# A two-layer attention and expert kernel: an order of its own for each engine in the second layer, gathers that add, and value products in pairs

## The chip, the cores and the metric

The kernel runs on one core of a Trainium2 chip. The metric is the device time of one execution in microseconds (us), taken as the median of several executions. The core has TensorE (PE, matmuls; PEld is its weight load), VectorE (DVE), ScalarE (ACT), GpSimd (POOL) and SyncE (SP). Each engine takes its own instructions strictly in order, and engines wait for each other with semaphores.

## What is computed

Eight images of 512 tokens with 128 channels pass through two layers. Both layers begin with a layer norm and add the sum of an attention branch and an expert branch to the input. Cut to what matters here:

```
x  = L0_attn_x                              # 8 x 512 x 128
xn = layernorm(x)
x  = x + attn0(xn) + ffn0(xn)               # two softmax attentions (one with relative positions), top 4 of 32 experts
xn = layernorm(x)
x  = x + attn1(xn) + ffn1(xn)

attn1: qk = swish(xn @ Wqk + bqk); q = qk*gamma0 + beta0; k = qk*gamma1 + beta1; v = swish(xn @ Wv + bv)
       a  = 0.5 * (1 + erf((q k^T / S + bias - mu) / (std * sqrt 2))), zero above the diagonal;  a @ v
ffn1:  n = layernorm(xn) * w + b; top 1 of 8 experts, weight sigmoid(logit)
       xn + routed expert of n*weight + shared silu(n @ G) * (n @ U) @ D
```

## The kernel before

The work runs in stages that follow one another: attention of layer 0 (to about 1700 us), the 32 experts of layer 0 on rows sorted by expert (1757 to 1870 us), layer 1 in eight rounds of one image each (1892 to 2247 us), and the 8 experts of layer 1 with the output (to the end).

**Attention.** `attention_steps` puts steps into numbered slots. 64 groups of four heads (`g`), eight per image, take 16 slots each. In a slot TensorE makes one `max` product (L957, plus L960 where the group has relative positions), from which VectorE takes a row maximum (L1387), and one `prob` product (L980, plus L984 to L986), whose exponential ScalarE writes into a ring of eight `probs` buffers (L736). A `pv` step (L997) multiplies four finished buffers by `vext` (values of 8 channels, a one and 7 zeros per head): four heads side by side in four column strips of the array, two records each. `PV = (5, 10, 13, 17)` are the slots of a group's four `pv` steps. `rank` (L1020, L1021) counts tokens per expert, for four token tiles one after the other. Every step of that list is carried out by each engine in the list's order.

**Layer 1.** `layer1_steps` gives one list for all engines, with a period of 30 slots per round. POOL gathers 16 times per round (L658), four expert rows for each of four token tiles, into a buffer `yk`, and VectorE adds the four into `acc_all` (`x1`, L1514). `stats` and `scale` make two norms, with POOL's power (L663) for the root. Then: transposes to `xfT` and `xn1T`, the router and its choice (`top1`), `qk`, `v1l`, `q1`, the count per expert (`rank`, L1114 and L1115), the shared expert (`gate`, `up`, `down`), POOL's weighted copy `xe` (L669, L671), ScalarE's `xes` (L822) and four scatters (L682). `sim` fills `lz`; the error function is made of 1280 columns per row: ScalarE's absolute value, square, Ln and two Exp (L846 to L850), and on VectorE a chain of four Horner steps and two products (L1589 to L1597). On TensorE `attv` first adds half of the column sums of the values with a constant (L1160, eight records) and then the product (L1164); `fin` adds to `acc_all` (L1603). Of two adjacent rounds the error function's end overlaps the next round's beginning.

`MISC1`, `SIDE1` number the uses of two PSUM banks in the order of that list. The SP queue loads all weights; five small loads for layer 1 (`w_l1`, three broadcast rows) are among `LATE_LOADS` at the start.

Of the kernel before, what the change touches and what calls it, by code (L numbers as in the profile page):

```python
# [18 lines left out]
P = 128  # L19
TT = 4  # L20
# [12 lines left out]


KIND = (0, 0, 1, 0, 1, 0, 1, 1)
HEADS_OF = (0, 1, 0, 2, 1, 3, 2, 3)
GROUPS = 2 * NG
LAST_REL, LAST_PLAIN = 5, 7
PV = (5, 10, 13, 17)
# [9 lines left out]
LAP_PLACE = 122 * P  # L49
# [64 lines left out]
def layer1_steps(rounds):  # L114

    slots = {}
    for r in range(rounds):
        for n in range(TT * TOPK):
            slots.setdefault(30 * r - 30 + 3 * n // 2, []).append(("gather", r, n))
        for slot, what in ((0, "x1"), (3, "stats"), (7, "scale"), (9, "xfT"), (9, "xe"), (10, "resid"), (10, "xn1T"),  # L120
                           (12, "router"), (13, "top1"), (14, "qk"), (15, "v1l"), (16, "q1"), (17, "rank"), (17, "gate0"),
                           (18, "gate1"), (18, "xes"), (19, "rows"), (20, "sim"), (22, "up0"), (23, "up1"), (24, "lap0"),
                           (25, "down"), (25, "sign"), (32, "lap1"), (34, "lap2"), (37, "lap3"), (40, "attv"), (43, "fin")):
            slots.setdefault(30 * r + slot, []).append((what, r, 0))
        for n in range(TT):
            slots.setdefault(30 * r + 21 + n, []).append(("scatter", r, n))
    return [step for slot in sorted(slots) for step in slots[slot]]
# [7 lines left out]
def build(nc, io, out):  # L135
    rounds = io["x"].shape[0]
    steps = attention_steps(rounds)
    steps1 = layer1_steps(rounds)
# [6 lines left out]
    MISC1 = order_of(steps1, ("xfT", "router", "rank"))  # L145
    SIDE1 = order_of(steps1, ("xn1T", "v1l"))
# [5 lines left out]
    with ctx:  # L152
# [40 lines left out]
        biasl = sb("biasl", [P, T])  # L193
        w_att = sb("w_att", [P, 2, 3 * P])
        w_o = sb("w_o", [P, 2, P])
        w_l1 = sb("w_l1", [P, 2, P])
# [4 lines left out]
        rows = sb("rows", [P, 7, P])  # L201
        neghalf = sb("neghalf", [P, 2 * TT])
        vext = sb("vext", [P, 2, TT, 4 * HG, 16])
# [9 lines left out]
        rstd = sb("rstd", [P, 2 * TT])  # L213
        tiles_i = sb("tiles_i", [P, TILES0], I32)
# [9 lines left out]
         yk, xn1, z1, xfT, xn1T, qkT, q1T, k1T, _, v1, lz, la, lt, lp, sgn, sg, hm, xe, xes, lg, m81, i81, mask1,  # L224
         base1, sc1, o1, zin1, xinT1, sg1, hm1, hmT1, y1_tm, ends1, past1, width1, expert1_i,
         place1_i, tail1_i, count1, slots1, choice1, slot1f, tokens1, apart1,
         _, prep_t, prep_e, onehot, relc, shift) = region(
            [("u_hi", [P, 2, HG, T], F32R), ("u_lo", [P, 2, HG, T], F32R),
             ("probs", [P, 8, T], F32), ("kmask", [P, 3 * HG, T], F32R), ("qrep", [P, 3, T], F32R),
# [17 lines left out]
            [("yk", [P, 2, TT, TOPK, P], F32),  # L247
             ("xn1", [P, 2, TT, P], F32), ("z1", [P, TT, P], F32), ("xfT", [P, T], F32), ("xn1T", [P, T], F32),
             ("qkT", [P, T], F32), ("q1T", [P, T], F32), ("k1T", [P, T], F32),
             ("weights_place", [P, (E1 + 1) * 6 * P], F32), ("v1", [P, TT, P], F32),  # L250
             ("lz", [P, 10 * P], F32), ("la", [P, 10 * P], F32), ("lt", [P, 10 * P], F32), ("lp", [P, 10 * P], F32),
             ("sgn", [P, 10 * P], F32), ("sg", [P, 2, T], F32), ("hm", [P, 2, T], F32), ("xe", [P, TT, P], F32),
             ("xes", [P, TT, ROW1], F32), ("lg", [P, TT, E1], F32), ("m81", [P, TT, 8], F32), ("i81", [P, TT, 8], U32),
             ("mask1", [P, TT, E1], F32), ("base1", [P, TT, E1], F32),
             ("sc1", [P, TT], F32), ("o1", [P, T], F32),
# [5 lines left out]
             ("count1", [E1, 32], F32),  # L261
             ("slots1", [P, TT], I32), ("choice1", [P, TT], F32), ("slot1f", [P, TT], F32), ("tokens1", [P, TILES1], I32), ("apart1", [P, 4], F32)],
            [("bias_place", [P, LAP_PLACE], F32), ("prep_t", [P, T + P], F32), ("prep_e", [P, T + P], F32),
             ("onehot", [MAX_BUCKETS, T + P], F32), ("relc", [MAX_BUCKETS, 1], F32), ("shift", [P, 2, SHIFTS], F32)])
# [74 lines left out]
        gathered = [sem(f"gathered{i}") for i in range(2)]  # L339
        yk_used = sem("yk_used")  # L340
        var1_ready = sem("var1_ready")
        rstd1_ready = sem("rstd1_ready")
# [5 lines left out]
        fin_full = sem("fin_full")  # L348
# [6 lines left out]
        xe_ready = sem("xe_ready")  # L355
        xes_ready = sem("xes_ready")
        scattered1 = sem("scattered1")
# [6 lines left out]
        erft_ready = sem("erft_ready")  # L364
# [19 lines left out]
        (C_BQ, C_BK, C_GA, C_BA, C_G1, C_B1, C_BQK, C_GM0, C_GM1, C_BE0, C_BE1, C_LW, C_LB, C_Z, C_LN5, C_HALF) = range(16)  # L384
        R_BV, R_BO, R_BV1, R_LW, R_LB, R_G2, R_B2 = range(7)
# [29 lines left out]
        def up_turn(r, j):  # L415
# [12 lines left out]
                      (w_l1[:, 0, :], io["Wqk"]), (w_l1[:, 1, :], io["Wv"]),  # L428
                      (rows[:, R_G2, :], io["ln2_g"].partition_broadcast(P)),
                      (rows[:, R_B2, :], io["ln2_b"].partition_broadcast(P)),  # L430
                      (rows[:, R_BV1, :], io["bv"].partition_broadcast(P)),
                      (rows[:, R_LW, :], io["ln_w"].partition_broadcast(P)),
                      (rows[:, R_LB, :], io["ln_b"].partition_broadcast(P)))
# [6 lines left out]
        def _(sp):  # L440
# [60 lines left out]

            sp.dma_start(gate_up[:, 0:E1, 0:2 * P], io["gate_w"].rearrange("e d i -> d e i")).then_inc(ffn_loaded, 16)
# [40 lines left out]
            for r in range(rounds):  # L543
                sp.dma_start(yk[:, r // 4, r % 4, :, :], ys1[T * r:T * (r + 1), :].rearrange("(t p) c -> p t c", p=P))\
                    .then_inc(gathered1[r], 16)
# [6 lines left out]
        def _(pool):  # L552
# [98 lines left out]
            for what, r, n in steps1:  # L651
                b = r % 2
                if what == "gather":
                    if n == 0:
                        pool.wait_ge(slots_ready, r + 1)
                        if r >= 2:
                            pool.wait_ge(yk_used, r - 1)
# [3 lines left out]
                elif what == "stats":  # L661
                    pool.wait_ge(var1_ready, r + 1)
                    pool.tensor_tensor(rstd[:, :], var[:, :], neghalf[:, :], ALU.pow).then_inc(rstd1_ready, 1)  # L663
                elif what == "xe":

                    pool.wait_ge(z1_ready, r + 1)
                    if r:
                        pool.wait_ge(xes_ready, r)
                    after(pool.tensor_tensor(xe[:, :, :], z1[:, :, :],  # L669
                                             rows[:, R_LW:R_LW + 1, :].to_broadcast([P, TT, P]), ALU.mult))  # L670
                    pool.tensor_tensor(xe[:, :, :], xe[:, :, :],  # L671
                                       rows[:, R_LB:R_LB + 1, :].to_broadcast([P, TT, P]), ALU.add).then_inc(xe_ready, 1)
                elif what == "scatter":
                    if n == 0:
                        if r:
                            pool.wait_ge(scattered1, r * TT * 16)
                        pool.iota(xes[:, :, P:ROW1].bitcast(I32), [[P, TT], [0, ROW1 - P]], base=T * r, channel_multiplier=1)\
                            .then_inc(ids_ready, 1)
# [15 lines left out]
        def _(act):  # L694
# [21 lines left out]
            for step in steps:  # L716
# [13 lines left out]
                elif what == "prob":  # L730
# [3 lines left out]
                    if i >= 8:  # L734
                        act.wait_ge(pv_done, i // 4 - 1)
# [962 lines left out]
```

## Time and profile before

| | |
|---|---|
| median of 3 runs | 2357.82 us (2352.26 to 2362.13) |
| profiled execution | 2358.7 us |
| its span, first to last instruction | 2356.9 us |
| busy in the span: PE, DVE, ACT, POOL | 1952.4, 1372.6, 1080.8, 982.4 us |
| mean granted TensorE clock | 0.926 |

Busy time is the union of an engine's instructions. The time outside the span is 1.8 us. The page's slices of the span show PE busy 9 tenths in most slices up to 1700 us, and 4 to 6 tenths in layer 1. A granted clock of 1.00 is the upper of TensorE's two levels (2.4 GHz), 0.50 the lower (1.2 GHz), and a value between is a mix of both over the stretch.

### The profile page before, as it was taken

Reading aid. Unit: us, or ns where it says so; the run is one execution under the profiler, and the core shown is the slowest. Engines: PE = TensorE matmul, PEld = TensorE weight load, DVE = VectorE, ACT = ScalarE, POOL = GpSimd, SP = SyncE. Lnnn points to the kernel's source line nnn. Section 1 sums busy time; section 2 is a strip of 40 time slices with the busy share of each in tenths; the row PEclk is TensorE's granted clock in tenths of the full one; section 3 lists DMA queues with packets and bytes.
Section 4 is the critical chain, followed back from the end, with each engine's and each line's share of the span. In section 5 each row is a group of like instructions: output and inputs, shape, how many; then the busy total and the mean of one; then the engine's idle time right before and its main releaser. Section 6 shows DMA issues by size and latency. Waiting matters only on the chain.

```text
span 2356.9 us, 29256 instructions
## 1 busy us (share of the span) xinstructions
PE 1952.4 (83%) x9662; PEld 1261.5 (54%) x9662; DVE 1372.6 (58%) x2774; ACT 1080.8 (46%) x1892; POOL 982.4 (42%) x1146
## 2 busy tenths in 40 slices
PE   5999999899999989998998999899828646446475
PEld 3665666466556646655665665566418623233253
DVE  5566756766675666567566656755414455555533
ACT  1454555545455555555554555555503324434411
POOL 4331444335244433525443252544133466665214
PEclk9999999999999999999999999999959857767788
DMA  1000000000000000000000000000237511111023
GB/s 49 1 1 5 1 12 8 5 6 12 8 1 12 8 5 4 12 9 1 12 7 5 3 12 5 1 8 12 73 105 214 167 34 33 32 27 32 12 69 103
DMA packets 89998, 66.24 MB, mean 28 GB/s; under 512 B 11437, under 2 KB 82106, under 8 KB 89850
## 3 DMA queue, kind: packets, MB, share of 16 engines
q1 hardware_dynamic: 72154, 39.25, 5.8%
q0 software_dynamic: 10496, 21.58, 3.1%
q10 hardware_dynamic: 7200, 3.54, 0.5%
q8 instruction: 80, 1.31, 0.2%
q14 instruction: 68, 0.56, 0.1%
HBM read 35.80 MB, written 28.53 MB: 27 GB/s over the span
## 4 chain that ended last, share of the span: by engine, by line
PE 64%; DVE 17%; issue 7%; POOL 4%; SPq 3%; DMA 2%; ACT 2%; POOLq 1%; DVEq 0%; ACTq 0%
PE ring L957 10%; PE acc L997 9%; PE ring L980 8%; PE ring L986 5%; PE ring L985 5%; PE ring L984 5%; PE ring L960 4%; DVE negmax L1387 3%; PE misc L895 2%; DVE rot_a L1378 1%; PE acc L1160 1%; DVE rot_b L1379 1%; SPq L492 1%; PE ring L1135 1%; DMA yk<-ys,slots 1%
## 5 line engine op out<-in xcount | busy, mean ns | idle before, releaser
L1387 DVE TENSOR_REDUCE negmax<-ring 128x1 f32<-128x512 f32 x1024 | 693.7, 688 | 399.9 <-PE ring L957 250.9
L736 ACT ACTIVATE probs<-ring 128x512 f32<-128x512 f32 x1024 | 603.8, 597 | 524.9 <-PE ring L986 384.0
L957 PE MATMUL ring<-kmask,qrep 96*128 96x512 f32 x1024 | 462.1, 451 | 45.2 <-DVE negmax L1387 43.6
L980 PE MATMUL ring<-qrep,kmask 128*128 128x512 f32 x1024 | 416.1, 407 | 10.3 <-ACT probs L736 9.1
L957 PEld LDWEIGHTS ring<-kmask,qrep 96*128 96x128 f32 x1024 | 193.7, 189 | 335.4 <-DVE negmax L1387 191.4
L997 PE MATMUL acc<-probs,vext 128*16 128x512 f32 x2048 | 273.1, 605 | 1.2 <-ACT probs L736 1.2
L563 POOL TENSOR_TENSOR pool_spare<-neghalf 128x1 f32<-128x1 f32 x64 | 12.4, 193 | 571.0 <-ACT krep L729 570.8
L608 POOL TENSOR_TENSOR rot_a<-rot_a,rot_b 128x512 f32<-128x512 f32 x128 | 163.3, 1276 | 200.2 <-DVE rot_b L1379 199.3
L980 PEld LDWEIGHTS ring<-qrep,kmask 128*128 128x128 f32 x1024 | 194.9, 191 | 70.1 <-ACT probs L736 14.1
L613 POOL TENSOR_TENSOR u_lo<-rot_a,u_hi 128x512 fp32r<-128x512 f32 x128 | 164.4, 1284 | 98.0 <-ACT u_hi L741 98.0
L960 PE MATMUL ring<-pos_hi,u_hi 128*128 128x512 f32 x512 | 204.4, 399 | 0.0
L986 PE MATMUL ring<-u_lo,pos_hi 128*128 128x512 f32 x512 | 201.7, 394 | 0.0
L984 PE MATMUL ring<-u_hi,pos_hi 128*128 128x512 f32 x512 | 201.5, 394 | 0.0
L985 PE MATMUL ring<-u_hi,pos_lo 128*128 128x512 f32 x512 | 201.3, 393 | 0.0
L631 POOL DMA_INDIRECT xs<-xk,slots x128 | 128.0, 1000 | 108.0 <-ACT xk L768 70.1
L602 POOL TENSOR_SCALAR kmask<-krep,headmask 128x512 fp32r<-128x512 f32 x256 | 172.8, 691 | 0.0
L658 POOL DMA_INDIRECT yk<-ys,slots x128 | 138.2, 1080 | 44.6 <-issue 35.8
L1097 PE MATMUL misc<-ident,z 128*128 128x128 f32 x32 | 8.9, 434 | 156.4 <-DVE z L1259 156.4
L741 ACT ACTIVATE u_hi<-rot_a 128x512 fp32r<-128x512 f32 x128 | 80.6, 630 | 103.9 <-POOL rot_a L608 103.5
L985 PEld LDWEIGHTS ring<-u_hi,pos_lo 128*128 128x128 f32 x512 | 96.2, 188 | 23.1
L986 PEld LDWEIGHTS ring<-u_lo,pos_hi 128*128 128x128 f32 x512 | 96.1, 188 | 22.3
L1378 DVE TENSOR_TENSOR rot_a<-pair,cos_t 128x512 f32<-128x512 f32 x128 | 87.6, 684 | 35.1 <-PE pair L946 34.6
(292 smaller groups left out, 2882.7 us busy)
## 6 DMA issues: line engine op xcount, KB each, us to landing
ys<-y_tm SPq DMA_DIRECT2D x40, 256.0 KB, 2.7
zin<-xs SPq DMA_DIRECT2D x120, 64.0 KB, 2.1
zin<-xs SPq DMA_DIRECT2D x40, 66.0 KB, 1.9
zin<-xs ACTq DMA_DIRECT2D x40, 64.0 KB, 2.3
xs<-zeros SPq DMA_DIRECT2D x33, 64.0 KB, 1.5
x_in<-in_x SPq DMA_DIRECT2D x8, 256.0 KB, 2.8
xs<-xk,slots POOLq DMA_INDIRECT x128, 2.3
yk<-ys,slots POOLq DMA_INDIRECT x128, 2.6
```

The source lines that it names most:

```text
L602: ins = pool.tensor_scalar(kmask[:, HG * (g % 3) + h, :], krep[:, :], headmask[:, h:h + 1], 1.0, ALU.mult, ALU.mult)
L608: pool.tensor_tensor(rot_a[:, k % 2, :], rot_a[:, k % 2, :], rot_b[:, k % 2, :], ALU.add).then_inc(usum_ready, 1)
L613: pool.tensor_tensor(u_lo[:, u_of(g), n, :], rot_a[:, k % 2, :], u_hi[:, u_of(g), n, :].bitcast(F32), ALU.subtract).then_inc(ulo_ready, 1)
L736: act.activation(probs[:, i % 8, :], ring2[:, i % 2, :], ACT.Exp, scale=float(HD) ** -0.5).then_inc(ring2_free, 1)
L957: ins = pe.matmul(ring1[:, r % 2, :], qrep[0:96, g % 3, t * P:(t + 1) * P], kmask[0:96, HG * (g % 3) + h, :], start=True, stop=not rel(g))
L960: ins = pe.matmul(ring1[:, r % 2, :], u_hi[:, u_of(g), h, t * P:(t + 1) * P], pos_hi[:, :], start=False, stop=True)
L980: ins = pe.matmul(ring2[:, r % 2, :], kmask[:, HG * (g % 3) + h, at_keys], qrep[:, g % 3, :], start=True, stop=not rel(g))
L984: pe.matmul(ring2[:, r % 2, :], pos_hi[:, at_keys], u_hi[:, u, h, :], start=False, stop=False)
L985: pe.matmul(ring2[:, r % 2, :], pos_lo[:, at_keys], u_hi[:, u, h, :], start=False, stop=False)
L986: ins = pe.matmul(ring2[:, r % 2, :], pos_hi[:, at_keys], u_lo[:, u, h, :], start=False, stop=True)
L997: ins = pe.matmul(acc[32 * h:32 * h + 16, :], vext[:, KIND[g % GROUPS], n, HG * HEADS_OF[g % GROUPS] + h, :], probs[:, (g * 16 + HG * n + ...
L1387: dve.tensor_reduce(negmax[:, g % 2, t, h:h + 1], ring1[:, r % 2, :], AX.X, ALU.max, negate=True).then_inc(ring1_free, 1)
```

## The change

Attention: the ring `probs` has 12 buffers instead of 8; a group's four `pv` steps lie at slots 10, 10, 18, 18 instead of 5, 10, 13, 17, so that two follow each other directly; `vext` has 9 columns per head instead of 16; `rank` is two matmuls over all four tiles instead of eight.

Layer 1: each engine has its own list of steps with a time for each, and a period of 26 per round, so that steps of two rounds are interleaved differently on each engine. The gathers add into `acc_all` directly; a tile's gather waits for that tile's gather before it, and the tiles alternate. `x1` is gone from VectorE; the roots are made on VectorE by a bit guess and three steps instead of POOL's power. POOL's `xe` is replaced by a transpose of `xfT` on TensorE (`xeT`), which ScalarE's `xes` reads from PSUM. The Horner chain is replaced by two quadratic factors: ScalarE makes two squares with a bias (`s1`, `s2`), VectorE two fused products (`lap1`, `lap2`), then `lap3`, `lap4`. The half column sums are `vs`, small matmuls with widths of 4 to 1 columns, copied to `cvec` and added as a bias when ScalarE copies the result out in four pieces (`o1`). `v1` has two buffers. Three loads for layer 1 move on the SP queue to the start of the expert stage of layer 0, two are dropped.

```diff
-PV = (5, 10, 13, 17)
+NPROB = 12
+PV = (10, 10, 18, 18)
+PERIOD1 = 26
+LAYER1 = {
+    "PE": (("xn1T", 3.6), ("xfT", 5.5), ("qk", 8.7), ("v1l", 9.9), ("router", 11.1), ("sim", 15.9), ("gate0", 18.1),
+           ("xeT", 19.3), ("simb", 20.2), ("rank", 21.2), ("gate1", 21.9), ("up0", 23.1), ("vs", 24.3), ("up1", 25.0),
+           ("down", 32.1), ("attv", 38.7), ("fin", 43.2)),
+    "DVE": (("stats", 0), ("xn1", 2.4), ("z1", 4.2), ("top1", 12.7), ("v1l", 15.8), ("sim", 18.9), ("scx", 20.1),
+            ("simb", 21.3), ("rank", 22.3), ("sgn", 23.1), ("up0", 29.4), ("up1", 31.2), ("lap1", 31.9), ("lap2", 33.4),
+            ("lap3", 35.6), ("lap4", 37.1), ("resid", 42.3), ("fin", 44.1)),
+    "ACT": (("xn1T", 6.4), ("xfT", 9.6), ("qk", 10.4), ("q1", 12.4), ("scexp", 17.2), ("v1", 18.7), ("gate0", 20.6),
+            ("xes", 21.2), ("abs", 22.5), ("gate1", 23.8), ("ln", 24.4), ("vs", 26.9), ("ext", 27.2), ("s1", 29.7),
+            ("s2", 31.0), ("sq", 32.8), ("ex2", 34.1), ("o1", 41.8)),
+    "POOL": tuple(("gather", -27 + 1.5 * n) for n in range(TT * TOPK))
+            + (("ids", 16.7),) + tuple(("scatter", 23 + 1.6 * n) for n in range(TT)),
+}
 # POOL, layer 1
+                    t, k = n % TT, n // TT
+                    c = t * TOPK + k
+                    if r or k:
+                        pool.wait_ge(gathered[t], 16 * (TOPK * r + k))
                     pool.indirect_dma_start(
-                        yk[:, b, n // TOPK, n % TOPK, :], None, ys0, bass.IndirectOffsetOnAxis(slots0[:, r, n:n + 1], 0),
-                        ).then_inc(gathered[b], 16)
+                        acc_all[:, r, t, :], None, ys0, bass.IndirectOffsetOnAxis(slots0[:, r, c:c + 1], 0),
+                        compute_op=ALU.add).then_inc(gathered[t], 16)
-                    pool.tensor_tensor(rstd[:, :], var[:, :], neghalf[:, :], ALU.pow).then_inc(rstd1_ready, 1)
 # DVE, layer 1
+                for n in range(3):
+                    after(dve.scalar_tensor_tensor(root[:, :], rstd[:, :], -0.5, rstd[:, :], ALU.mult, ALU.mult))
+                    after(dve.tensor_tensor(root[:, :], root[:, :], var[:, :], ALU.mult))
+                    after(dve.scalar_tensor_tensor(rstd[:, :], root[:, :], 1.5, rstd[:, :], ALU.add, ALU.mult))
...
-                    for k in range(TOPK):
-                        ins = dve.tensor_tensor(acc_all[:, r, :, :], acc_all[:, r, :, :], yk[:, b, :, k, :], ALU.add)
 # ACT, layer 1
+                elif what == "s1":
+                    act.activation(ls1[:, :], lt[:, :], ACT.Square, bias=col(C_S1)).then_inc(s1_ready, 1)
 # PE, layer 1
-                    for jt in reversed(range(TT)):
-                        pe.matmul(acc[:, jt * P:T], v1[:, jt, :], cols[:, C_HALF:C_HALF + 1].to_broadcast([P, T - jt * P]),
-                                  start=False, stop=False)
```

## Rows read from the trace of the kernel before

**Rows 1.** Windows of two stages: span; busy us by engine; clock; DMA; GB/s.

```profile
400.00:600.00 200.00, 188.45 (x942) 118.86 (x942) 128.00 (x240) 105.59 (x194) 85.06 (x92) 1.00 0.02 7
1892.00:2245.00 353.00, 187.06 (x652) 111.07 (x652) 199.82 (x550) 138.37 (x176) 198.01 (x175) 0.72 0.10 27
```

**Rows 2.** Timeline, start and us: layer 1's first and last sums.

```profile
1892.05 2.87 DVE L1514 TENSOR_TENSOR acc_all<-acc_all,yk 128x512 f32<-128x512 f32 x4 [4.95 <-DMA yk<-ys,slots]
2246.18 0.69 DVE L1603 TENSOR_TENSOR acc_all<-acc_all,pair 128x512 f32<-128x512 f32 x1 [6.07 <-PE pair L1172]
```

**Rows 3.** Chain that ended last, one round of layer 1: start, us.

```profile
2029.80 3.97 PE acc L1160 x8
2033.77 2.16 PE acc L1164 x8
```

**Rows 4.** Timeline of PE around one value product.

```profile
800.68 0.39 PE L960 MATMUL ring<-pos_hi,u_hi 128*128 128x512 f32 x1
800.91 0.39 PE L980 MATMUL ring<-qrep,kmask 128*128 128x512 f32 x1
801.23 1.05 PE L997 MATMUL acc<-probs,vext 128*16 128x512 f32 x8
802.22 0.50 PE L957 MATMUL ring<-kmask,qrep 96*128 96x512 f32 x1
802.55 0.40 PE L960 MATMUL ring<-pos_hi,u_hi 128*128 128x512 f32 x1
```

**Rows 5.** The page's groups: value products; busy us, mean ns.

```profile
L997 PE MATMUL acc<-probs,vext 128*16 128x512 f32 x2048 | 273.1, 605 | 1.2 <-ACT probs L736 1.2
```

**Rows 6.** Windows of two of one image's eight groups.

```profile
535.90:554.10 18.20, 17.74 (x92) 10.04 (x90) 13.56 (x23) 12.16 (x22) 12.90 (x14) 1.00 0.06 18
656.80:683.50 26.70, 22.49 (x113) 13.34 (x113) 21.52 (x51) 15.09 (x29) 16.58 (x17) 1.00 0.00 1
```

**Rows 7.** Timeline of PE: first and last records of a rank step.

```profile
1699.80 0.41 PE L1020 MATMUL misc<-mask,below 128*128 128x32 f32 x2
1701.38 0.39 PE L1021 MATMUL misc<-cums,ones 128*128 128x32 f32 x2
```

**Rows 8.** Groups by line, layer 1: gathers; busy us, mean ns, idle.

```profile
L658 POOL DMA_INDIRECT yk<-ys,slots x111 | 121.4, 1093 | 31.9 <-issue 30.9
```

**Rows 9.** Timeline of POOL: two gathers of one round.

```profile
2040.50 0.94 POOL L658 DMA_INDIRECT yk<-ys,slots  x1 [0.30 <-issue]
2041.75 0.94 POOL L658 DMA_INDIRECT yk<-ys,slots  x1 [0.30 <-issue]
```

**Rows 10.** The gathers' line: issue to landing.

```profile
DMA to landing us min/median/max: 2.4/2.6/4.1
```

**Rows 11.** Groups by line, layer 1: DVE's last product of a round.

```profile
L1597 DVE SCALAR_TENSOR_TENSOR la<-la,sgn 128x1280 f32<-128x1280 f32 x8 | 11.9, 1492 | 0.3
```

**Rows 12.** Timeline of DVE: two small operations in a chain.

```profile
2019.63 0.17 DVE L1248 TENSOR_SCALAR var<-mv 128x4 f32<-128x4 f32 x1
2019.83 0.18 DVE L1251 RECIPROCAL var<-var 128x4 f32<-128x4 f32 x1
```

**Rows 13.** Timeline of ACT: four copies, square, table load, Ln.

```profile
2046.66 1.27 ACT L822 ACTIVATE xes<-xe,sc 128x128 f32<-128x128 f32 x4
2051.03 1.27 ACT L847 ACTIVATE lp<-lz 128x1280 f32<-128x1280 f32 x1
2052.30 1.28 ACT L848 ACT_TABLE_LOAD   x1
2053.59 1.27 ACT L848 ACTIVATE lt<-lt 128x1280 f32<-128x1280 f32 x1
```

**Rows 14.** Windows within one round of layer 1.

```profile
2036.00:2043.00 7.00, 5.24 (x43) 4.58 (x41) 3.86 (x26) 4.22 (x7) 5.35 (x7) 1.00 0.20 53
2043.00:2047.30 4.30, 4.30 (x7) 1.77 (x8) 0.74 (x4) 2.78 (x7) 0.00 (x0) 0.60 0.06 15
```

**Rows 15.** Timeline of the SP queue: one small load.

```profile
1869.77 0.35 SPq L523 DMA_DIRECT2D onehot<-in_onehot  x1
```

More of the change, by code:

```diff
@@ L48 @@
 TILES1 = TOKENS // P + E1
-LAP_PLACE = 122 * P
+LAP_PLACE = 118 * P
 SORT0, SORT1 = TILES0 // 4, TILES1 // 4
@@ L111, in attention_steps, with layer1_steps @@
     return [step for slot in sorted(slots) for step in slots[slot]]
-def layer1_steps(rounds):
-    slots = {}
-    for r in range(rounds):
[L118 to L127, printed above, removed]
+PERIOD1 = 26
[3 more added lines that the diff above has]
+           ("down", 32.1), ("attv", 38.7), ("fin", 43.2)),
[6 rows of a table added]
+    "POOL": tuple(("gather", -27 + 1.5 * n) for n in range(TT * TOPK))
+            + (("ids", 16.7),) + tuple(("scatter", 23 + 1.6 * n) for n in range(TT)),
+}
+def layer1_steps(engine, rounds):
+    got = []
+    for r in range(rounds):
+        seen = {}
+        for what, at in LAYER1[engine]:
+            seen[what] = seen.get(what, -1) + 1
+            got.append((PERIOD1 * r + at, (what, r, seen[what])))
+    return [step for at, step in sorted(got)]
 def order_of(steps, names):
@@ L803, in _ @@
                     act.activation(flat(y_tm[:, g % 3, :, :]), (acc, misc)[g % 2][:, :], ACT.Copy).then_inc(y_ready, 1)
-            for what, r, n in steps1:
-                if what == "xfT":
+            for what, r, n in order1["ACT"]:
+                if what == "xn1T":
+                    act.wait_ge(side1_full, SIDE1[what, r, 0] + 1)
+                    act.activation(xn1T[:, :], pair[:, 0, :], ACT.Copy).then_inc(side1_free, 1)
+                elif what == "xfT":
                     act.wait_ge(misc1_full, MISC1[what, r, 0] + 1)
@@ L842, in _ @@
                     act.activation(sg[:, a, :], ring2[:, i % 2, :], ACT.Silu).then_inc(gates_free, 1)
-                elif what == "lap0":
+                elif what == "xes":
+                    act.wait_ge(score_ready, r + 1)
+                    act.wait_ge(side2_full, SIDE2["xeT", r, 0] + 1)
+                    if r:
+                        act.wait_ge(scattered1, r * TT * 16)
+                    for t in range(TT):
+                        ins = act.activation(xes[:, t, 0:P], pair[:, 1, t * P:(t + 1) * P], ACT.Copy, scale=sc1[:, t:t + 1])
+                    ins.then_inc(xes_ready, 1)
+                elif what == "abs":
@@ new lines, in _ @@
+            for what, r, n in order1["DVE"]:
+                full = [P, TT, E1]
+                if what == "stats":
+                    for t in range(TT):
+                        dve.wait_ge(gathered[t], 16 * TOPK * (r + 1))
+                    norm_twice(acc_all[:, r, :, :])
+                elif what == "xn1":
+                    if r >= 2:
+                        dve.wait_ge(side1_full, SIDE1["xn1T", r - 2, 0] + 1)
+                    norm_scale(acc_all[:, r, :, :], xn1[:, r % 2, :, :], 0, range(TT)).then_inc(xn1_ready, 1)
+                elif what == "z1":
@@ L1564, in _ @@
                     dve.tensor_copy(slots1[:, :], slot1f[:, :]).then_inc(rows1_ready, 1)
-                elif what == "v1l":
-                    dve.wait_ge(side1_full, SIDE1[what, r, 0] + 1)
-                    dve.tensor_tensor(v1[:, :, :], tiles(pair[:, 0, :]), rows[:, R_BV1:R_BV1 + 1, :]
-                                      .to_broadcast([P, TT, P]), ALU.add).then_inc(side1_free, 1)
-                elif what == "sim":
+                elif what in ("sim", "simb"):
                     if r:
-                        dve.wait_ge(down_full, r)
-                    for jt in range(TT):
+                        dve.wait_ge(lz_used, r)
+                    for jt in ((0, 1) if what == "sim" else (2, 3)):
                         i = up_turn(r, jt)
```

341 lines of the change are left out of this document (189 added, 152 removed).

## The prediction

> **What bounds the kernel now.** I read the busy windows first, stage by stage, because the bound differs between stages. In the middle of the attention PE is busy for 188 of 200 us at the full clock, DVE for 128 and ACT for 106 [rows 1]: there PE sets the time. In layer 1 nobody does: of 353 us PE is busy 187, DVE 200, ACT 138 and POOL 198, the clock is 0.72 [rows 1]. The chain of waits tells why: a round goes through DVE's error function, TensorE's column sums (3.97 us) and value product (2.16 us) [rows 3], then choice, `sim`, ScalarE, and round again, with little of the next round beside it. Layer 1 lasts from 1892.05 to 2246.87, 354.8 us or 44.4 per round [rows 2]. So in the attention I price PE's time, and in layer 1 I look for the engine or loop that sets a new period P.
>
> **Attention: pairs.** An ordinary PE record starts 0.23 us after the one before; from the last record ahead of a value product to the second one behind it pass 802.55 - 800.91 = 1.64 us, where two ordinary starts would take 0.46: a `pv` step costs 1.18 [rows 4]. Its eight records take 1.05 together and one lasts 0.605 [rows 4, 5], so its second four start about 0.45 after the first. Two steps in a row need two more such starts, 0.90, and the change of shape of the array, before and behind, is paid once: 0.28 less per pair. There are 64 groups with two pairs each, so at most 128 x 0.28 = 36 us. I take it in full in six of eight groups, where DVE has room (a group of 18.20 us has PE at 17.74 and DVE at 13.56 [rows 6]). In the last two of an image (26.70 us, PE 22.49, DVE 21.52 [rows 6]) a pair of 2.1 us is longer than the two row maxima that its ring of two lets DVE make meanwhile, and I take nothing. That gives 27 us. Twelve `probs` buffers let the exponentials go on until the pair at slot 10 or 18 frees theirs; without them ScalarE would stand at every pair. Nine instead of sixteen columns change the weights, not the 512 columns that stream: nothing. The step after the heads (`onT`) comes two slots behind them instead of three, so PE may stand there, up to 1 us in each of 8 images.
>
> **Attention: count per expert.** 16 records start within 1699.80 to about 1701.6, so one each 0.11 us, 1.79 in all [rows 7]. Two matmuls make four records, 0.45 at that rate: 1.34 less, eight times, 10.7 us, seven of them where PE is the bound and the last on the chain to the end of the stage. With the pairs 37.7; less some of what `onT` may cost I take 36, bounds 15 and 47.
>
> **Layer 1: sums of a round.** POOL loses the power and `xe`, and keeps 16 gathers, four scatters and a count of ids. A gather starts 1.25 us after the one before where nothing disturbs [rows 9] and 1.09 + 0.30 = 1.39 in the mean of layer 1 [rows 8, 9], which holds the slow ones right behind the power. At the scatters' equal price that is 20 x 1.25 = 25.0 to 20 x 1.39 = 27.8. DVE was busy 199.8/8 = 25.0 [rows 1]; it loses the four sums of `x1` (2.87 [rows 2]) and two of six long products (2 x 1.49 [rows 11]), and gains some ten small operations for the roots at 0.20 each [rows 12]: 21.2, and 0.03 between each of forty instructions that depend on each other: 22.4. ACT was busy 138.4/8 = 17.3 with three table loads [rows 1]; it gains two squares of 1.27, a small copy of 0.2, the copy-out in four pieces (1.27 instead of 0.6) and, as the order puts a Silu on either side of the Exp of `scexp`, two more loads of 1.28 [rows 13]: 23.3, with gaps 23.8. PE was busy 23.4; the column sums (3.97 at a mixed clock [rows 3]) shrink to eight tiny records (0.9) and the count from 16 records to 4, `xeT` adds 0.5: about 19 at the old clock.
>
> **Layer 1: loops.** POOL's order ties rounds together: from a scatter of round r-1 the four scatters and the 16 gathers of r+1 take 25.2, the last lands 2.6 after its issue [rows 10], some 1.7 behind the end of its instruction, so 27 in all; then round r+1 runs from `stats` to its scatter, nearly all of DVE's list, 21.6 plus waits. Two periods hold the two: (27 + 21.6)/2 = 24.3, and 25.5 with 2.4 us of waits. ACT's loop is `xes`, absolute value, gate, Ln, Exp, two squares, `xn1T`, square, Exp (14.0 with two loads), `lap3` and `lap4` (3.0), `attv` (2.2 at the full clock [rows 3], 4.3 at the lower), the copy-out 1.3, `scexp`, `v1` and a gate (4.1 with two loads): 24.6 to 26.7. So POOL at 25.0 to 27.8 and this loop are about even, and I take **P = 27**, 25.2 as the lower bound.
>
> The clock is the first unknown. It was 1.00 in a stretch of 7 us with 1.76 of pauses in it, and 0.60 in the 4.3 us right behind that, with PE busy throughout [rows 14]. PE's share rises from 53% to some 70%, which speaks for more of the upper level; if it stays as it is, `attv` and the router stand on the chain at the lower one, P about 29.
>
> The adding gather is the second: no row shows it. Below it can't cost less than the plain one's 1.25 as POOL still writes the same list of rows; above, if each had to wait for its own landing, 2.6 + 0.3 = 2.9 [rows 9, 10]. The wait in the change is for the gather four back, 5.0 us earlier, and the longest landing was 4.1 [rows 10], so it's hidden with 0.9 to spare; behind the waiting gather stand POOL's scatters and the next gathers, and behind those `stats`. I take 1.25 to 1.39, as nearest.
>
> The roots leave POOL, and DVE's bit guess needs no other engine; the wait that they replace was filled by the error function. The three loads that move on the SP queue stand ahead of the big weight loads, 0.35 us each [rows 15]; the first tiles of the expert stage are issued before them, so nothing waits; uncovered it would be 1 us once. VectorE's new wait for these weights falls 100 us after their issue: nothing.
>
> **The sum.** The first `stats` starts at about 1892, as the first gathers land then as before and `x1` is gone. The last round starts 7 x 27 = 189 later and lasts 43: 21.6 to the end of `sim`, then alone absolute value to the second Exp (12.4), `lap3` and `lap4` 3.0, `attv` 2.2 to 3, copy-out 1.3, transpose and sum 1.4. Layer 1 ends at 1892 + 232 = 2124 instead of 2246.87: 122.8 less. With 36 of the attention, 2358.7 - 158.8 = 2199.9. This is against the profiled execution (span 2356.9); the median of the runs is 0.9 lower, so **2199**.
>
> **A rule weighed.** A table load started where the square ended (2051.03 + 1.27 = 2052.30) and the next activation 1.29 later [rows 13]: nothing else shows. The Trainium skill, ScalarE: Activation LUTs (What ACT_TABLE_LOAD costs), states that every switch of table also pays a drain of about 1.38 us, 2.66 in all. By its figure the five loads of a round would make ACT 30.7 (an estimate from that page) and the time some 2225; the trace bears it out nowhere.
>
> **The rivals.**
> Adding gathers are dearer on POOL, half as much again: 0.94 x 1.5 + 0.30 = 1.71, P = 16 x 1.71 + 5.2 = 32.6, 2199 + 7 x 5.6 = 2238; if twice, 2290. For it: the gather must read, add and write; against: POOL only writes the list. Chance 0.17.
> The pairs pay nothing, as DVE and ACT stand idle in them and the rings of two then hold PE up: 2199 + 27 = 2226, with waits at `onT` 2234. For it the last groups of an image, against it the six others. Chance 0.08.
> ACT empties at each switch of table: an activation of 1.27 per load in the open, five per round, P = 23.8 + 6.4 = 30.2 and 2221. The load that starts where the square ends [rows 13] speaks against it. Chance 0.05.
> The orders block each other, and the change does not do what it says: an engine's list stands at a step whose input comes late, and a round overlaps no more than now; P = 40, 2290. Chance 0.03.
> Slower than before: the gathers go one landing at a time. The place is POOL's list, the price 2.9 each, P = 16 x 2.9 + 5.2 = 51.6 and 2199 + 7 x 24.6 = 2371. It decides from the point at which 7 (P - 27) eats the 159 us, P = 49.7, or 2.8 us per gather. Chance 0.03.
>
> **How the numbers follow.** The forecast has 0.64, its own range 2175 (P = 25.2, attention 47) to 2222 (P = 29, attention 25). The range of 2170 to 2250 takes in the pairs that pay nothing, the switches and the lower half of the dearer gathers. What a measurement of this kernel can tell from no change is about 0.5%, 12 us. Only the last rival is slower by that; a mixture could end near zero: faster 0.95, same 0.02, slower 0.03.
>
> **What would show it.** `fin` sums 26 to 28 us apart; gathers 1.25 to 1.4 apart with no wait ahead of the fifth; POOL busy over 0.7 of layer 1, and layer 1 ending near 230 us after its start. In the attention the group of 18.2 us falling to 17.6, and the record behind a pair starting 1.9 after its first. A gap on POOL ahead of each gather, or one on DVE ahead of `top1`, would make the prediction wrong.

## The result and the profile after

| | before | after |
|---|---|---|
| median of 4 runs each | 2357.53 us (2352.26 to 2362.13) | **2286.2 us** (2284.74 to 2287.43) |
| ratio, 95% interval | | 0.9697 (0.9683 to 0.971) |
| span of the profiled execution | 2356.9 us | 2283.4 us |
| first transpose of the expert stage | 1756.9 us | 1721.9 us |
| first gather of layer 1 | 1870.0 us | 1839.7 us |
| end of layer 1 | 2246.9 us | 2172.8 us |

The change is faster by 71 us, not by the 159 that were forecast, and 2286 lies outside the range of 2170 to 2250. The attention gave 35.0 us in these two executions (36 were forecast). From its first gather to its end layer 1 fell from 376.9 us to 333.1, by 43.8 where 122.8 were forecast: the miss is there.

The page of the kernel after: busy time, POOL's DMA queue, the chain, and the group of the value products.

```profile
PE 1868.7 (82%) x9502; PEld 1236.0 (54%) x9502; DVE 1336.1 (59%) x2792; ACT 1126.2 (49%) x1956; POOL 1016.5 (45%) x1122
...
q0 software_dynamic: 24832, 21.58, 4.8%
...
PE 59%; DVE 14%; POOL 13%; issue 6%; SPq 4%; ACT 2%; DMA 2%; POOLq 1%; ACTq 0%; DVEq 0%
...
L1028 PE MATMUL acc<-probs,vext 128*9 128x512 f32 x2048 | 249.5, 605 | 0.1
```

A value product still takes 0.605 us a record [rows 5], with 9 columns as with 16. The queue that POOL fills has 24832 packets; in the kernel before it had 10496, for the same 21.58 MB.

Windows of the kernel after, to be read beside [rows 1] and [rows 6]: layer 1 from its first statistics to its end, then the two groups of the attention that stood there.

```profile
1871.60:2172.80 301.20, 146.01 (x592) 89.18 (x592) 164.50 (x567) 185.24 (x241) 221.75 (x151) 0.73 0.23 32
520.99:540.39 19.40, 17.78 (x91) 10.05 (x90) 13.51 (x23) 12.18 (x22) 12.88 (x14) 1.00 0.06 21
642.28:667.27 24.99, 22.36 (x112) 13.30 (x113) 21.64 (x51) 14.91 (x29) 16.57 (x16) 1.00 0.00 1
```

DVE has 164.5/8 = 20.6 us a round (21.2 were forecast), ACT 185.2/8 = 23.2 (23.3), PE 146.0/8 = 18.3 (19): these sums held. POOL is now the busiest engine of layer 1. The timeline of DVE has layer 1's first statistics and last sum (beside [rows 2]):

```profile
1871.64 0.87 DVE L1562 BATCH_NORM_STATS2 stat<-acc_all 128x6 f32<-128x128 f32 x4 [14.99 <-DMA acc_all<-ys,slots]
2172.09 0.69 DVE L1677 TENSOR_TENSOR acc_all<-acc_all,pair 128x512 f32<-128x512 f32 x1 [6.14 <-PE pair L1219]
```

The eight sums of L1677 come 37.3 to 38.3 us apart, but for the last, which has no gathers beside it and comes 26.3 behind the seventh. P is 37.6, where 27 was forecast. The gathers' line in the kernel after says why (duration least, median and most; for what POOL waited; who waited for it; and the landing):

```profile
L677 POOL DMA_INDIRECT acc_all<-ys,slots x128: 1534/1552/2771, 1839.7 to 2123.9; - x128
...
  DMA acc_all<-ys,slots: 0.3, 1
...
  DVE stat L1562: 117.2, 8
...
DMA to landing us min/median/max: 3.2/3.3/4.6
```

The chain that ended last agrees, here by line over a little more than one round (1939 to 1980 us) and two of its gathers (start, us):

```profile
by line: POOL acc_all L677 70.5%; issue 16.3%; POOL xs L690 14.7%; POOL xes L683 0.5%
...
1962.22 1.54 POOL acc_all L677
1963.77 0.30 issue
1964.07 1.54 POOL acc_all L677
1965.62 0.30 issue
```

An adding gather occupies POOL for 1.55 us where the plain one took 0.94 [rows 9]. It lands 3.3 after its issue instead of 2.6 [rows 10], but that delay stays hidden: POOL waited 0.3 us in all for an earlier landing. What counts is POOL's own time. The mean of a gather in layer 1 is 1.694 us (groups by line, below in the first experiment), 1.99 with the 0.30 of its issue; 16 x 1.99 = 31.9, four scatters of 1.00 + 0.30 make 5.2, the ids 0.4: 37.5, the period. The chain of the round holds nothing but POOL and its issues, and DVE waits 117.2 us for gathers.

### The profile page after: what moved, and what is told of

Same layout as the page of the kernel before. It is cut to its first block, busy times and chain, and to the rows that moved or that the text cites. A ratio compares the mean times of both kernels' runs of the same rounds, so it can differ in the third digit from the quotient of the medians.

```text
span 2283.4 us, 29080 instructions
## 1 busy us (share of the span) xinstructions
PE 1868.7 (82%) x9502; PEld 1236.0 (54%) x9502; DVE 1336.1 (59%) x2792; ACT 1126.2 (49%) x1956; POOL 1016.5 (45%) x1122
## 3 DMA queue, kind: packets, MB, share of 16 engines
q0 software_dynamic: 24832, 21.58, 4.8%
## 4 chain that ended last, share of the span: by engine, by line
PE 59%; DVE 14%; POOL 13%; issue 6%; SPq 4%; ACT 2%; DMA 2%; POOLq 1%; ACTq 0%; DVEq 0%
PE ring L988 10%; PE acc L1028 9%; POOL acc_all L677 9%; PE ring L1011 7%; PE ring L1016 5%; PE ring L1015 5%; PE ring L1017 5%; DVE negmax L1436 4%; PE ring L991 3%; DVE rot_a L1427 2%; DVE rot_b L1428 2%; PE misc L926 2%; SPq L508 1%; POOL xs L690 1%; PE misc L933 1%
## 5 line engine op out<-in xcount | busy, mean ns | idle before, releaser
L988 PE MATMUL ring<-kmask,qrep 96*128 96x512 f32 x1024 | 454.5, 444 | 73.4 <-DVE negmax L1436 71.6
L1028 PE MATMUL acc<-probs,vext 128*9 128x512 f32 x2048 | 249.5, 605 | 0.1
L677 POOL DMA_INDIRECT acc_all<-ys,slots x128 | 215.3, 1682 | 45.7 <-issue 37.4
L1135 PE MATMUL pair<-ident,xn 128*128 128x128 f32 x32 | 8.9, 432 | 158.5 <-DVE xn L1306 158.5
L1028 PEld LDWEIGHTS acc<-probs,vext 128*9 128x9 f32 x2048 | 43.8, 90 | 129.5 <-issue 113.1
L1017 PEld LDWEIGHTS ring<-u_lo,pos_hi 128*128 128x128 f32 x512 | 96.2, 188 | 23.3
```

The lines of the kernel that those rows point to most:

```text
L677: pool.indirect_dma_start(acc_all[:, r, t, :], None, ys0, bass.IndirectOffsetOnAxis(slots0[:, r, c:c + 1], 0), compute_op=ALU.add).then_in ...
L988: ins = pe.matmul(ring1[:, r % 2, :], qrep[0:96, g % 3, t * P:(t + 1) * P], kmask[0:96, HG * (g % 3) + h, :], start=True, stop=not rel(g))
L1017: ins = pe.matmul(ring2[:, r % 2, :], pos_hi[:, at_keys], u_lo[:, u, h, :], start=False, stop=True)
L1028: ins = pe.matmul(acc[32 * h:32 * h + HD + 1, :], vext[:, KIND[g % GROUPS], n, HG * HEADS_OF[g % GROUPS] + h, :], probs[:, (g * 16 + HG * ...
```

## The experiments

Each was timed beside the kernel before on the same chip; ratios are to that, and 0.001 is 2.4 us. The kernel before took 2354.5 to 2357.5 us in these series, so medians of two series can be compared to some 3 us only; where the ratios say otherwise, both are given.

| what is changed in the kernel after | median us | ratio (interval) |
|---|---|---|
| gathers don't add (the sum of the four rows is left out) | 2209.51 | 0.9386 (0.9372 to 0.9401) |
| plain gathers, sums on VectorE | 2216.55 | 0.9414 (0.9399 to 0.9428) |
| value products apart | 2306.78 | 0.9791 (0.9776 to 0.9806) |
| value products apart in groups 2, 4, 6 | 2290.77 | 0.9722 (0.9707 to 0.9737) |
| count per expert in eight matmuls | 2295.36 | 0.9745 (0.9732 to 0.9759) |
| three loads later | 2282.73 | 0.9696 (0.9682 to 0.9709) |
| long products in halves | 2285.36 | 0.9702 (0.9687 to 0.9717) |
| the same with a pause between halves | 2282.25 | 0.9678 (0.9659 to 0.9696) |
| sums on VectorE, groups 2, 4, 6 apart, loads later | 2214.22 | 0.9399 (0.9386 to 0.9412) |
| sums on VectorE, loads later | **2212.81** | **0.9387** (0.9372 to 0.9402) |

**Gathers that don't add.** The same order, waits and destination.

```diff
                         acc_all[:, r, t, :], None, ys0, bass.IndirectOffsetOnAxis(slots0[:, r, c:c + 1], 0),
-                        compute_op=ALU.add).then_inc(gathered[t], 16)
+                        ).then_inc(gathered[t], 16)
```

> The changed kernel with gathers that write instead of add, all else kept (the four expert rows of a token overwrite each other instead of being summed: that part of the computation is left out). Theory: POOL is the bound of layer 1 because an adding gather takes 1.55 us of it and a plain one 0.94. Then a round's POOL list falls from 16 x 1.99 + 5.5 = 37.4 us to 16 x 1.25 to 1.39 + 5.5 = 25.5 to 27.7, the period of a round from 37.6 to about 27, the first 16 gathers from 30 to 20 us, and the time by 7 x 10.6 + 10 = 84 to about 2202 (2190 to 2225). Rival: the period comes from the orders of the engines or from the wait for a tile's earlier landing; then it stays over 35 us and the time over 2270.

Groups by line over layer 1: busy us and mean ns, first of the kernel after.

```profile
L677 POOL DMA_INDIRECT acc_all<-ys,slots x112 | 189.8, 1694 | 33.2 <-issue 32.9 <-DMA acc_all<-ys,slots 0.3
```

The same line of this experiment:

```profile
L677 POOL DMA_INDIRECT acc_all<-ys,slots x111 | 120.3, 1084 | 32.9 <-issue 32.0 <-DMA acc_all<-ys,slots 0.9
```

POOL's queue in this experiment's page:

```profile
q0 software_dynamic: 10496, 21.58, 3.2%
```

And its window from the first statistics to the end of layer 1:

```profile
1863.30:2095.50 232.20, 150.99 (x592) 91.53 (x592) 163.20 (x567) 185.32 (x241) 152.72 (x151) 0.79 0.14 42
```

One argument of the instruction is worth 76.7 us by the medians (73 by the ratios). The gather is back at 1.08 us, the period is 27.6 (sums from 1901.8 to 2094.8, seven periods), the first sixteen gathers take 20.5 us instead of 30.1, and from `stats` to the end pass 232.2, as forecast (232). Two small misses cancel in that: from the first statistics to the last pass 186.7 us (189 forecast), and from there to the end 45.5 (43). So at the plain price the sum of layer 1's forecast stands. The packets fall back to 10496: the adding form has (24832 - 10496)/128 = 112 more per gather, and they carry no more bytes.

**Plain gathers, sums on VectorE.** The gathers go into a double buffer `gk`, and VectorE adds four times per round.

```diff
+                        gk[:, r % 2, n // TOPK, n % TOPK, :], None, ys0, bass.IndirectOffsetOnAxis(slots0[:, r, n:n + 1], 0),
...
+                if what == "x1":
+                    dve.wait_ge(gathered[r % 2], TT * TOPK * 16 * (r // 2 + 1))
+                    for k in range(TOPK):
+                        ins = dve.tensor_tensor(acc_all[:, r, :, :], acc_all[:, r, :, :], gk[:, r % 2, :, k, :], ALU.add)
```

> The changed kernel with plain gathers into a double buffer, as before the change, and VectorE summing the four rows ahead of the statistics; the rest of the new orders kept. Theory (POOL's time for an adding gather): period 27 to 29, as VectorE's list grows from 22.4 to 25.3 us and POOL's falls to 25.5 to 27.7; 10 us less ahead of the first round, 2.9 more for its sums; 2286 - 7 x 9.5 - 7 = 2212 (2200 to 2235). Rival (orders or landings): a period over 35 and 2280 or more, since VectorE has more to do.

The period is 28.3. What the adding gather saves VectorE is 4 x 0.69 = 2.8 us a round; what it costs POOL is 16 x 0.61 = 9.8. Returning the sums to VectorE is 69.7 us faster than the change.

**Value products apart.** The old slots; twelve `probs` buffers and nine columns stay.

```diff
-PV = (10, 10, 18, 18)
+PV = (5, 10, 13, 17)
```

> The changed kernel with the value products at slots 5, 10, 13, 17 again (ring of 12 and 9 columns kept). Theory of the forecast: the pairs are worth 27 us, so 2313. Rival, from the groups' lengths after (four kinds of group shorter by 0.6 to 2.5 us, two longer by 1.2 and 1.9): the pairs take back part of their gain where VectorE has to keep up, net 1.8 to 2.5 us per image, 14 to 20 in all: 2300 to 2306, with the two longer groups back at 18.2.

Pairs are worth 20.6 us by the medians (22 by the ratios). The timeline of PE in the kernel after, around one pair:

```profile
510.37 0.40 PE L1017 MATMUL ring<-u_lo,pos_hi 128*128 128x512 f32 x1
510.69 1.91 PE L1028 MATMUL acc<-probs,vext 128*9 128x512 f32 x16
512.53 0.50 PE L988 MATMUL ring<-kmask,qrep 96*128 96x512 f32 x1
512.87 0.40 PE L1011 MATMUL ring<-qrep,kmask 128*128 128x512 f32 x1
```

From the last record ahead of the pair to the second behind it (510.37 to 512.87) pass 2.50 us, where two ordinary starts take 0.46: a pair costs 2.04 against 2 x 1.18 = 2.36. So 0.32 at this pair, a little above the 0.28 forecast. The median of all 128 pairs is the same 2.04: 41 us of starts are saved, and 20.6 arrive. The waits moved as well. Groups by line of PE from 420 to 1460 us, with the idle time ahead of each in the last column, first of the kernel after:

```profile
L988 PE MATMUL ring<-kmask,qrep 96*128 96x512 f32 x654 | 291.5, 446 | 48.4 <-DVE negmax L1436 47.9
...
L926 PE MATMUL misc<-ident,o_sb 128*128 128x128 f32 x164 | 24.8, 274 | 3.6 <-DVE hT L1403 2.8 <-ACT sg L767 0.8
...
L926 PE MATMUL misc<-ident,x_tm 128*128 128x128 f32 x20 | 3.3, 286 | 0.4
```

The same lines with the steps apart:

```profile
L988 PE MATMUL ring<-kmask,qrep 96*128 96x512 f32 x643 | 290.9, 452 | 31.7 <-DVE negmax L1436 31.5
...
L926 PE MATMUL misc<-ident,o_sb 128*128 128x128 f32 x160 | 24.2, 274 | 12.9 <-DVE hT L1403 8.6 <-ACT sg L767 4.4
...
L926 PE MATMUL misc<-ident,x_tm 128*128 128x128 f32 x20 | 3.3, 287 | 5.5 <-POOL x_tm L642 5.5
```

With pairs PE stands 16.7 us longer in front of the row maxima's ring, and 14.4 less in front of the transposes of L926 at the end of an image. The two idle times nearly cancel, so they don't account for the half that is lost. Part of it is that a wait costs more than its idle time: a record that waits 0.59 us (at 522.66) starts 0.97 after the one before it, where 0.23 is ordinary, so 0.74 are lost; and from 100 to 1580 us PE waits 105 times for row maxima, with the steps apart 55 times (to 1600 us). The rest stays open. The changes fall where the forecast had it the other way round: the group of 18.2 us, which was to fall to 17.6, takes 19.4 to 20.1 in the kernel after, and the group of 26.7, which was to give nothing, takes 25.0. With the steps apart the former is back at its old time (window of this experiment):

```profile
531.82:550.01 18.19, 17.72 (x91) 9.99 (x90) 13.58 (x23) 12.14 (x22) 12.92 (x14) 1.00 0.06 19
```

**Apart in groups 2, 4 and 6 alone.** If those groups lose by pairs, the mixture should gain.

```diff
+PV = tuple((5, 10, 13, 17) if g in (2, 4, 6) else (10, 10, 18, 18) for g in range(GROUPS))
...
-            put(16 * g + PV[t], "pv", g, t)
+            put(16 * g + PV[g % GROUPS][t], "pv", g, t)
```

> The changed kernel with value products apart (5, 10, 13, 17) in groups 2, 4 and 6 of an image, in pairs in the five others. Theory: in groups 2 and 4 VectorE's row maxima and rotations stand idle during a pair and PE then waits for them; with the products apart these groups go back from 19.4 and 20.1 to 18.2 us and group 6 from 25.7 to about 25.2, the others keep their gain: 3.6 us less per image, 2286 - 27 = 2259 (2255 to 2268). Rival: the longer groups pay for the shorter neighbours (work that only moved between them); then groups 1, 3 and 5 take back what 2 and 4 give, and the time stays at 2280 or more.

It doesn't: it is 4.6 us slower than with pairs in all groups (6 by the ratios), takes 204.8 us per image instead of 204.4, and groups 2 and 4 (of 0 to 7) take 19.8 each instead of 19.4 and 20.1. From 420 to 1460 us PE's waits fall back to those with all steps apart (33.0 us in front of the row maxima's ring, 19.4 in front of L926), but what the pairs of these groups saved goes with them. The second pair of a group stands at slot 18, two slots into the next group's window, so a group's window holds its neighbour's work, and a window alone can't say which group loses.

**Count per expert in eight matmuls.** As before, four tiles one after the other.

```diff
+                    for t in range(TT):
+                        pe.matmul(misc[:, t * E0:(t + 1) * E0], below[:, :], mask0[:, t, :], start=True, stop=False)
+                        ins = pe.matmul(misc[:, t * E0:(t + 1) * E0], ones[:, :], cums[:, t, :], start=False, stop=True)
```

> The changed kernel with the attention's count per expert in eight matmuls again. Theory of the forecast: sixteen records at 0.11 us instead of four cost 1.34 us in each of eight images, on PE's bound: 2286 + 10.7 = 2297 (2295 to 2299), and the group that holds the step 1.3 us longer. Rival: the records lie under waits that PE has anyway; then under 3 us, 2286 to 2289.

Worth 9.2 us by the medians and 11.3 by the ratios (10.7 forecast). In the kernel after the timeline of PE has the step's two pairs of records:

```profile
1664.89 0.49 PE L1050 MATMUL misc<-mask,below 128*128 128x128 f32 x2
1665.21 0.39 PE L1052 MATMUL misc<-cums,ones 128*128 128x128 f32 x2
```

**Three loads later.** `w_l` and the row are issued behind the big weights.

```diff
-            for dst, ap in LAYER1_LOADS:
-                sp.dma_start(dst, ap).then_inc(ffn_loaded, 16)
             sp.dma_start(gate_up[:, 0:E1, 0:2 * P], io["gate_w"].rearrange("e d i -> d e i")).then_inc(ffn_loaded, 16)
...
                 sp.dma_start(dst, ap).then_inc(bias_loaded, 16)
+            for dst, ap in LAYER1_LOADS:
+                sp.dma_start(dst, ap).then_inc(ffn_loaded, 16)
```

> The changed kernel with the three moved loads issued on the SP queue behind the expert stage of layer 0, with the loads of the bias. Theory: these three loads, ahead of seven large ones, delay the row loads of that stage; it lasted 117.8 us from its first transpose to the first gather, 113.1 before; then 3 to 5 us go, 2281 to 2283. Rival: the stage is longer for another reason (the state of the queues at its start), and the time stays at 2286.

The medians give 3.5 us, the ratios nothing, as the kernel before was 3 us faster on this chip. The stage itself settles it: from its first transpose to the first gather pass 116.2 to 119.0 us in the eight profiles with the early loads, and 113.4 to 115.3 in the three with the late ones; 113.1 in the kernel before. So three to four us, not nothing. The SP queue's timeline in the kernel after shows them behind the first row loads and ahead of the big weights, 0.47 us each:

```profile
1723.81 1.36 SPq L508 DMA_DIRECT2D zin<-xs  x3
1725.22 0.42 SPq L519 DMA_DIRECT2D w_l<-in_Wqk  x1
1725.70 0.42 SPq L519 DMA_DIRECT2D w_l<-in_Wv  x1
```

From the end of these row loads to the start of the next ones pass 13.97 us (to 1739.14), in the kernel before 11.05: 2.9 more, of which 1.4 are the three loads themselves. The issues of the big weights take the rest; why they are longer isn't shown.

**Long products in halves.** Twelve of the 128 gathers take over 2.2 us. POOL's timeline in the kernel after, one stretch:

```profile
1946.68 2.74 POOL L677 DMA_INDIRECT acc_all<-ys,slots  x1 [0.30 <-issue]
1949.72 1.57 POOL L677 DMA_INDIRECT acc_all<-ys,slots  x1 [0.30 <-issue]
1951.60 2.59 POOL L677 DMA_INDIRECT acc_all<-ys,slots  x1 [0.31 <-issue]
```

DVE's timeline in the same stretch, its four long products:

```profile
1946.50 1.48 DVE L1660 SCALAR_TENSOR_TENSOR la<-ls,lt 128x1280 f32<-128x1280 f32 x1
1948.08 1.49 DVE L1664 SCALAR_TENSOR_TENSOR la<-ls,la 128x1280 f32<-128x1280 f32 x1
1949.68 1.56 DVE L1668 TENSOR_TENSOR la<-la,lp 128x1280 f32<-128x1280 f32 x1
1951.28 1.49 DVE L1671 SCALAR_TENSOR_TENSOR la<-la,sgn 128x1280 f32<-128x1280 f32 x1
```

The gathers of 1946.68 and 1951.60 begin 0.18 and 0.32 us into a product and end 1.44 and 1.42 after that product does; all twelve begin 0.15 to 0.32 into one. (The gather of 1949.72 begins 0.04 into a product and isn't held.) If the product's own length is what holds them, halves should hold them half as long.

```diff
-                    dve.scalar_tensor_tensor(la[:, :], ls1[:, :], K1, lt[:, :], ALU.add, ALU.mult).then_inc(lap_used, 1)
+                    for c in HALVES:
+                        ins = dve.scalar_tensor_tensor(la[:, c], ls1[:, c], K1, lt[:, c], ALU.add, ALU.mult)
+                    ins.then_inc(lap_used, 1)
```

The other three products are halved likewise.

> The changed kernel with VectorE's four long products of the error function in two halves of 640 columns each, the same work. In the changed kernel 12 of 128 gathers take over 2.2 us, and each begins 0.15 to 0.32 us into one of these 1.49 us products and ends 1.1 us after its end. Theory: a gather's list is held until the running product ends; with halves of about 0.78 it is held for half the time: none over 2.3 us, some 1.2 us less per round, 2286 - 8 = 2278 (2274 to 2282). Rival: the slow gathers come from something else that falls there, or from all of VectorE's reads in sum; then as many stay over 2.2, and the time stays within 2283 to 2290.

The time stays at 2285.4 us, and the halves do it for half of the gathers. Six gathers that begin in the first half of `lap4` take 1.99 to 2.01: they end 1.42 after that half does. But six that begin in the first half of `lap1` still take 2.79 to 2.83. One of them, in POOL's timeline of this experiment:

```profile
1950.48 2.79 POOL L678 DMA_INDIRECT acc_all<-ys,slots  x1 [0.31 <-issue]
```

And DVE's two halves, which the timeline shows as one stretch:

```profile
1950.29 1.55 DVE L1662 SCALAR_TENSOR_TENSOR la<-ls,lt 128x640 f32<-128x640 f32 x2
```

It ends 1.43 after the second half does: it was held through both, which follow each other without a pause. So either it isn't the product that holds it, or it may have to wait until DVE pauses.

**Halves with a pause.** The second half waits for the end of the first, a pause of some 0.03 us.

```diff
                         ins = dve.scalar_tensor_tensor(la[:, c], ls1[:, c], K1, lt[:, c], ALU.add, ALU.mult)
+                        if c is HALVES[0]:
+                            after(ins)
```

> As the kernel with halved products, but the second half waits for the first to end, which leaves VectorE idle for some 0.03 us between them. With halves that follow each other directly 6 of 128 gathers still took 2.8 us, held through both halves. Theory: a gather is let through in the first pause of VectorE's long product, so with a pause after 0.8 us none stays over 2.3 us. The round gets 0.5 to 1 us shorter, but the pauses cost VectorE 0.5: 2281 to 2286. Rival: the hold lasts as long as the step does, pauses or not; then 6 or more gathers stay over 2.5 us.

Now no gather takes over 2.15 us, and the period is 36.5 in the median of its rounds (32.9 to 38.8). The gathers' line of this experiment:

```profile
L678 POOL DMA_INDIRECT acc_all<-ys,slots x128: 1534/1552/2145, 1846.6 to 2122.9; - x128
```

That shows that the products hold them: with the pause the five that begin 0.14 to 0.20 into the first half of `lap1` end 1.43 to 1.44 after that half, not after the second; five that begin 0.09 to 0.10 into the second half of `lap4` end 1.41 to 1.42 after that one. The traces with plain gathers say the same without any halves: in the first experiment 24 gathers begin 0.25 to 1.09 us into one of the four products, and all 24 end 0.81 to 0.84 after it. Why without a pause one pair of halves held the gather as one and the other didn't stays open. The gain is small, since twelve gathers of 128 are concerned. The Trainium skill, SBUF — State Buffer (Who interferes with whom), states that an instruction of DVE with two inputs in SBUF contends with one of GpSimd that reads SBUF; the trace agrees for these products, which have two inputs there, while a gather has its list of slots there (up to 2.77 us instead of 1.55). But two inputs are not the whole condition in this kernel: the step that fills `sgn` (L1647) has one input in SBUF and holds gathers too, two of them in the kernel after (1.98 and 1.89 us, each ending 1.41 after it) and six in the kernel with halves. That reading the list is the part that waits was not tried.

**The best together.** Sums on VectorE, the loads late, and once also the mixture of groups.

> Plain gathers with VectorE's sums, the value products in pairs in groups 0, 1, 3, 5 and 7 only, and the three loads behind the expert stage. If the three effects are independent, as they lie in three stages: 2286 - 69.7 (measured for the gathers) - 27 (expected) - 3.5 (measured for the loads) = 2186 (2180 to 2195). Rival, that the pairs' groups only trade time: 2212.

> Plain gathers with VectorE's sums and the three loads behind the expert stage; value products in pairs everywhere, as in the changed kernel. If the effects add: 2286.2 - 69.7 - 3.5 = 2213 (2209 to 2216). Rival: pairs in five groups of eight are as good in this kernel as pairs in all, and both come out at 2214, as measured for that one.

2214 and 2213 us: the mixture adds nothing, and the other two add up (2286.2 - 69.7 - 3.5 = 2213.0). The second is the kernel to keep: 0.9387 of the time before, and 73 us below the change.

## Why the prediction missed

**The step that failed** is the price of the adding gather: "Below it can't cost less than the plain one's 1.25 as POOL still writes the same list of rows ... I take 1.25 to 1.39, as nearest." What POOL does for an adding gather is not the same: its queue has 112 more packets per gather, and it takes 0.61 us longer (that these packets are what takes the time was not tried): 1.99 per gather instead of 1.39, P = 37.6 instead of 27.6, and the first sixteen gathers take 9.5 us more. From the first statistics to the end of layer 1 pass 301.2 us instead of 232.2, that is 69.0; with the 9.5 it is 78.5, where the spans of the two executions differ by 77.6. The bound from below held; the value was taken at that bound, although the row that it came from showed another kind of gather. Of the signs that were named, POOL's busy share came (221.75 of 301.2 us, 0.74), and but for 0.3 us in all no wait for a landing stood ahead of the gathers; their distance of 1.25 to 1.4 did not come, it is 1.84 and more.

**The rival was the result.** "Adding gathers are dearer on POOL" had 0.17 and two prices, half as much again (1.71, 2238) and twice (2290). The measured 1.99 lies between, and by that rival's own formula gives P = 16 x 1.99 + 5.2 = 37.0 and 2199 + 7 x 10.0 = 2269; with the 9.5 us of the first round's gathers, which the formula left out, 2279. The argument against it (POOL only writes the list) was a mechanism that no row of before could show. As the addition saves DVE only 2.8 us a round, and POOL was forecast as one of the two loops that set the period, little was needed to make it a loss; that was the term to keep wide.

**Attention, 36.** The seven profiles with the change's attention untouched start the expert stage at 1721.9 to 1728.7, that is 28 to 35 us earlier than before; undoing the parts gave 20.6 + 9.2 = 29.8 (33.5 by the ratios). Pairs were mis-sized, 27 against 20.6: "I take it in full in six of eight groups, where DVE has room" is the part that failed: in groups 2 and 4 PE waits 1.2 and 2.0 us an image for row maxima, with the steps apart it waited for none, and in the last group, which was to give nothing, other waits fell. The count, 10.7 against 9.2 to 11.3, can't be told from its forecast.

**The loads, "nothing".** They cost three to four us. The cover that was named (first tiles issued before them) holds for those tiles; the next row loads stand behind them on the same queue and start 2.9 us later.

**The slow gathers [rows 8]** were put down to POOL's power ahead of them, which the change removes. In the trace of before six gathers take 2.21 us; each begins 0.19 behind the power's end and also 0.17 into the product of L1596, and ends 0.89 after it. The runs of halves, and the plain gathers without any power ahead of them, show that it is the product that counts, and products of that length remain.

**The sum of the miss.** 76.7 of the gathers, 3.5 of the loads and 36 - 29.8 = 6.2 of the attention are 86.4 of the 87.2 us between 2199 and 2286.2. That it closes so well is luck, as these medians come from several series: by the ratios the same parts are 73, 0 and 2.5, some 76. Within the profiled executions, where the forecast's span is 2198.1 and the measured one 2283.4, the 85.3 between them are by stage 79.1 of the gathers (9.9 ahead of the first statistics, 69.2 from there on), 4.7 of the expert stage, 1.0 of the attention and 0.6 behind layer 1. (The upper end of the forecast's own range, P = 29 with 25 of the attention, adds up to 2224 and not 2222; that changes nothing here.)

**What held.** That POOL sets the new period (it was forecast about even with ScalarE's loop); the sums of DVE, ACT and PE; that the wait for a landing stays hidden; that from `stats` on 232 us pass at the plain price. The rival of the emptied ScalarE falls: with five table loads a round ACT is busy 23.2 and the period of the kernel with plain gathers is 27.6. By the figure of the Trainium skill, ScalarE: Activation LUTs (What ACT_TABLE_LOAD costs), ACT alone would have needed 30.7 (the estimate given ahead); the measurement decides. The orders don't block each other, and the clock of layer 1 stayed a mixture, 0.73 after and 0.79 with plain gathers (0.72 before).

## What to carry to other kernels

An operation put into a DMA wasn't free here for the engine that issues it: price such a form by a row of that very form, and where there is none, let the range reach up to the price at which the trade loses. Before moving work onto an engine that will set the period, multiply the unknown by its count per period; here 16 x 0.61 on POOL bought 2.8 on VectorE. And where steps are paired on an engine, look at the waits of the whole image and not of one group: they move.

## What was not expected of the hardware

An adding indirect gather of 128 rows took POOL 1.55 us instead of 0.95 (medians), landed 3.3 us after its issue instead of 2.5, and put 112 more packets into POOL's queue, with no more bytes. And a gather that begins 0.15 to 0.32 us into a long product of DVE is held at least until that product ends, up to 2.77 us instead of 1.55; it ends 1.41 to 1.44 us after the product that held it, a plain one 0.81 to 0.84 after (0.89 in the kernel before).
